# A sparse expert layer: routing moved into the attention ahead of it, rows in fixed regions, results written by token

**Profiler page.** How to read it: one execution, slowest core, us unless ns; L and a number is a source line. 1 busy time by engine, 2 the same in 40 slices (tenths; PEclk the granted TensorE clock), 3 DMA queues, 4 the chain that set the end, 5 groups by cost and what they waited for, 6 DMA issues and landing times. The chain is left out here.

```text
span 1509.9 us, 23242 instructions
## 1 busy us (share of the span) xinstructions
PE 1241.9 (82%) x7077; PEld 709.4 (47%) x7098; DVE 803.3 (53%) x2230; ACT 511.1 (34%) x1019; POOL 338.0 (22%) x533
## 2 busy tenths in 40 slices
PE   5279999999985999999999957898840899999960
PEld 4146666666652444444444423454420456566530
DVE  2267676676635776667666435544650333444352
ACT  2025555555561233223322213333410333333310
POOL 2333333333100000000000023323217700070025
PEclk9989999999996999999999977656965899999985
DMA  7866445444309400000000001111001211131112
GB/s 187 210 197 182 96 105 120 97 107 114 82 3 248 172 1 1 1 0 0 1 0 0 0 22 45 31 27 34 25 2 52 84 42 36 38 85 47 38 60 73
DMA packets 106171, 100.60 MB, mean 67 GB/s; under 512 B 16160, under 2 KB 99104, under 8 KB 103584
## 3 DMA queue, kind: packets, MB, share of 16 engines
q1 hardware_dynamic: 101984, 91.08, 23.5%
q0 software_dynamic: 4096, 8.40, 1.9%
HBM read 50.02 MB, written 41.94 MB: 61 GB/s over the span
## 5 line engine op out<-in xcount | busy, mean ns | idle before, releaser
L842 ACT ACTIVATE region<-bank 128x512 f32<-128x512 f32 x136 | 81.2, 597 | 237.5 <-PE bank L1580 237.4
L808 ACT ACTIVATE region<-bank 128x512 f32<-128x512 f32 x256 | 139.2, 596 | 63.0 <-PE bank L1447 62.5
L1182 DVE TENSOR_TENSOR region<-region,bank 128x512 f32<-128x512 f32 x136 | 93.4, 687 | 112.3 <-PE bank L1583 99.6
L1592 PE MATMUL bank<-region 128*128 128x512 f32 x272 | 140.6, 598 | 6.6 <-DVE region L1190 3.5
L1580 PE MATMUL bank<-region 128*128 128x512 f32 x272 | 140.9, 600 | 1.0 <-ACT region L833 0.8
L635 POOL TENSOR_SCALAR var_e<-mv 128x2 f32<-128x2 f32 (+1 forms) x40 | 9.0, 226 | 585.3 <-DVE mv L978 585.3
L1583 PE MATMUL bank<-region 128*128 128x512 f32 x272 | 139.4, 594 | 0.0
L1348 DVE COPY region<-bank 128x512 f32<-128x512 f32 x80 | 55.4, 692 | 150.7 <-PE bank L1744 150.7
L1023 DVE TENSOR_REDUCE nmax<-bank 128x2 f32<-128x512 f32 x128 | 88.1, 688 | 55.2 <-PE bank L1420 54.6
L1734 PEld LDWEIGHTS bank<-region 128*128 128x128 f32 x640 | 77.4, 191 | 40.1 <-issue 40.1
L1187 DVE TENSOR_TENSOR region<-region,bank 128x512 f32<-128x512 f32 x128 | 88.1, 688 | 13.0
(11 more groups left out here) (249 smaller groups left out, 2375.6 us busy)
## 6 DMA issues: line engine op xcount, KB each, us to landing
region<-own_q_scr SPq DMA_DIRECT2D x16, 768.0 KB, 6.0
region<-kc_scr SPq DMA_DIRECT2D x2, 3072.0 KB, 21.3
own_q_scr<-q_parts SPq DMA_DIRECT2D x32, 192.0 KB, 2.8
region<-own_k_scr SPq DMA_DIRECT2D x32, 192.0 KB, 5.5
region<-q_parts SPq DMA_DIRECT2D x96, 64.0 KB, 2.5
xs_dram<-yu SPq DMA_DIRECT2D x2, 2560.0 KB, 17.2
region<-xs_dram SPq DMA_DIRECT2D x80, 64.0 KB, 1.8
ys_dram<-region SPq DMA_DIRECT2D x80, 64.0 KB, 1.5
```

The source lines that it names most:

```text
L808: act.activation(PR_OWN[u % 4][:, i, :], tr_ps[i][:, :], ACT.Exp, scale=SCALE).then_inc(O.probs[i], 1)
L842: act.activation(hid_s[:, slot, :], gate_ps[slot][:, :], ACT.Silu).then_inc(f.s_ready, 1)
L1182: dve.tensor_tensor(hid_t[:, slot, :], hid_s[:, slot, :], up_ps[slot][:, :], ALU.mult)\
L1592: pe.matmul(y_ps[:, :], w_down, hid_h[:, 1 - slot, :], start=(u == 1), stop=(u == units))\
```

**Old kernel.**

| | us |
|---|---|
| median of 3 runs (lowest, highest) | 1507.63 (1507.32, 1511.72) |
| the profiled execution, its span | 1511.71, 1509.9 |
| PE busy | 1241.9 (82%) |
| DVE busy | 803.3 (53%) |
| ACT busy | 511.1 (34%) |
| POOL busy | 338.0 (22%) |
| granted TensorE clock, mean | 0.904 of full speed |
| one store of 512 KB to `out`, to landing | 2.6 |

**Task.**

```python
x = x + L1_xattn(layernorm(x), ctx)            # 16 heads of 8, 64 context rows per batch
# L1_ffn: T = 4096 tokens, H = 128, I = 512, E = 8, TOP_K = 2
h = layernorm(x).reshape(-1, H)
probs = softmax(h @ gate_w.T)
w, idx = top_k(probs, 2)
w = w / sum(w)                                  # of the two chosen
for each expert e:                              # g, u = split(h @ gate_up[e].T)
    acc += combine[:, e] * (silu(g) * u @ down[e].T)
x = x + acc
```

**Modification.** The logits of a chunk of two batches (one at the very end) are routed in eight parts, spread over the slots of the attention. Each expert owns a region of 4096 rows in DRAM. A row is 136 wide: 128 channels, two expert codes, two weights, two places. Four scatters per batch are issued in the attention steps. After attention a small table gives each of 71 tiles its expert and its first row; the tiles are written out one by one, with no loops. Each tile's result is scaled by the row's weight and scattered to its token's place for choice 0 or 1; padding rows go to a dump. At the end, plain loads bring both sets of results in, and VectorE adds them. The softmax over all experts is replaced by the exponential of the difference of the two best logits. SyncE's two kinds of transfers in an attention step change order.

```diff
-SH = -(-(HT * K1 + E1 - 1) // NBUF) * NBUF      # 40
-ST = 2 * SH                                     # 80
+SH = 40
+REGION = B * T
+ROW = 136
+ST = (B * T * K1 + E1 * (P - 1)) // P           # 71
+CHUNKS = [(b, b + 1) for b in range(0, B - 2, 2)] + [(B - 2,), (B - 1,)]
-CTX_FIRST, CTX_LAST = -2, B + 5
+CTX_FIRST, CTX_LAST = -2, B + 4
...
+    for c, bs in enumerate(CHUNKS[:-3]):
+        put(c, (bs[-1] + 5, 3), (2, 1, 1, 1, 1, 1, 1))
+    put(len(CHUNKS) - 3, (B + 2, 3), (3, 2, 2, 0, 1))
+    put(len(CHUNKS) - 2, (B + 3, 3), (4, 2, 2))
+    put(len(CHUNKS) - 1, (B + 4, 3), (8,))
+def scatter_batches(s):
+    if s > B + 2:
+        return {B + 3: [B - 5, B - 4, B - 3], B + 4: [B - 2, B - 1]}[s]
+    b = s - 8
+    return [b] if alive(b) else []
... SyncE: fill of the regions; loads and stores
-                             yu[:, 0:C].unsqueeze(1).broadcast_to([P, SH, C])).then_inc(S.xs_zeroed, 16)
+            sp.dma_start(xs_dram.rearrange("(a p) c -> p a c", p=P),
+                         yu[:, 0:ROW].unsqueeze(1).broadcast_to([P, E1 * NT + PADS, ROW])).then_inc(S.xs_filled, 16)
+            sp.wait_ge(S.scattered, 16 * 2 * NT)
+            sp.wait_ge(S.te_ready, 1)
+            for i in range(ST):
+                row = sp.value_load(row_of[0:1, i:i + 1], min_val=0, max_val=E1 * REGION + (PADS - 1) * P)
+                at_least(sp, S.x_taken, i - NBUF + 1)
+                at_least(sp, S.meta_ready, i - NBUF + 1)
+                sp.dma_start(tile_x[:, i % NBUF, :], xs_dram[bass.ds(row, P), :]).then_inc(S.tile_in[i % NBUF], 16)
+            for q in range(NBUF):
+                sp.wait_ge(S.written[q], 16 * len(range(q, ST, NBUF)))
+            for c in range(4):
+                sp.dma_start(first_y[:, 8 * c:8 * c + 8, :], y_rows[0, :, 8 * c:8 * c + 8, :]).then_inc(S.first_in[c], 16)
+                sp.dma_start(second_y[:, 8 * c:8 * c + 8, :], y_rows[1, :, 8 * c:8 * c + 8, :]).then_inc(S.second_in[c], 16)
... GpSimd: scatters in the attention's steps, then one per tile
+                for b in scatter_batches(s):
+                    pool.wait_ge(S.pos_ready, chunk_of(b)[0] + 1)
+                    for i in (2 * b, 2 * b + 1):
+                        for n in range(2):
+                            where = bass.IndirectOffsetOnAxis(ap=slot_no[:, n * NT + i:n * NT + i + 1], axis=0)
+                            pool.indirect_dma_start(out=xs_dram, out_offset=where, in_=xn_all[:, i, :], in_offset=None)\
+                                .then_inc(S.scattered, 16)
+            for i in range(ST):
+                q = i % NBUF
+                pool.wait_ge(S.y_ready, i + 1)
+                where = bass.IndirectOffsetOnAxis(ap=meta_i[:, q:q + 1], axis=0)
+                pool.indirect_dma_start(out=y_dram, out_offset=where, in_=tile_y[:, q, :], in_offset=None)\
+                    .then_inc(S.written[q], 16)
-            for i in range(NT):
-                for n in range(2):
-                    pool.indirect_dma_start(out=xs_dram[i // HT], out_offset=slots(i, n), in_=xn_all[:, i, :],
-                                            in_offset=None).then_inc(S.scattered[i // HT], 16)
-... (gathers of the results)
... VectorE: one chunk in eight parts, each `link` waits for its own end
+                if part == 0:
+                    first_max(logits)
+                    link(dve.tensor_copy(gap_c, best_c))
+                elif part == 1:
+                    pick(0)
+                elif part == 2:
+                    take(0)
+                    link(dve.scalar_tensor_tensor(out=others_c, in0=chosen_c[:, 0, :, :], scalar=-HUGE, in1=logits, op0=ALU.mult,
+                                                  op1=ALU.add))
+                elif part == 3:
+                    first_max(others_c)
+                elif part == 4:
+                    pick(1)
+                    dve.tensor_tensor(gap_c, best_c, gap_c, ALU.subtract).then_inc(S.gaps, 1)
+                elif part == 5:
+                    take(1)
+                    dve.tensor_tensor(sel..., ALU.add).then_inc(S.sel_ready, 1)
+                elif part == 6:
+                    dve.wait_ge(S.exps, c + 1)
+                    ... weights, 3 links
+                else:
+                    dve.wait_ge(S.side_full, SIDE_USE["K", c] + 1)
+                    ... rows in the regions, 3 links, pos_ready
... after attention: the table (13 links), then per tile
+            def meta(i):
+                q = i % NBUF
+                dve.wait_ge(S.tile_in[q], 16 * (i // NBUF + 1))
+                at_least(dve, S.written[q], 16 * (i // NBUF))
+                at_least(dve, S.y_ready, i - NBUF + 1)
+                row = tile_x[:, q, :]
+                link(dve.scalar_tensor_tensor(out=meta_t[:, q, :, :], in0=row[:, CODE:CODE + 2].unsqueeze(1).broadcast_to([P, 2, 2]),
+                                              scalar=code_of[:, i:i + 1],
+                                              in1=row[:, WEIGHT:WEIGHT + 4].rearrange("p (v n) -> p v n", v=2),
+                                              op0=ALU.is_equal, op1=ALU.mult))
+                link(dve.tensor_reduce(meta_s[:, q, :], meta_t[:, q, :, :], AX.X, ALU.add))
+                dve.tensor_scalar(meta_i[:, q:q + 1], meta_s[:, q, 1:2], dump[:, i:i + 1], None, ALU.max).then_inc(S.meta_ready, 1)
... ScalarE
-                act.activation(tile_y[:, q, :], y_ps[:, 0:P], ACT.Copy).then_inc(S.y_ready, 1)
+                act.activation(tile_y[:, q, :], y_ps[:, 0:P], ACT.Identity, scale=meta_s[:, q, 0:1]).then_inc(S.y_ready, 1)
... TensorE: ranks and counts of a chunk, in its slot
+                    pe.matmul(o[:, 0:E1 * n], tri[:, :], sel[:, 0:E1 * n], start=True, stop=False, skip_group_check=True)
+                    for d in range(1, n):
+                        pe.matmul(o[:, E1 * d:E1 * n], ones[:, :], sel[:, 0:E1 * (n - d)], start=False, stop=False,
+                                  skip_group_check=True)
+                    for j in range(n):
+                        last = pe.matmul(o[:, 32:40], ones[:, :], sel[:, E1 * j:E1 * j + E1], start=False, stop=(j == n - 1),
+                                         skip_group_check=True)
```

More of the change, by code:

```diff
@@ L172, in ctx_trans, with chunk_of, route_slots, put @@
     return (s - 2, 0) if k == 3 else (s - 3, k + 1)
+def chunk_of(b):
+    return next((c, bs.index(b)) for c, bs in enumerate(CHUNKS) if b in bs)
+def route_slots():
+    slots = {}
+    def put(c, first, counts):
+        part = 0
+        for i, n in enumerate(counts):
+            at = 4 * first[0] + first[1] + i
+            slots.setdefault((at // 4, at % 4), []).extend((c, part + j) for j in range(n))
+            part += n
+        assert part == PARTS
+    for c, bs in enumerate(CHUNKS[:-3]):
[3 more added lines that the diff above has]
+    put(len(CHUNKS) - 1, (B + 4, 3), (8,))
+    return slots
+ROUTE_AT = route_slots()
+def scatter_batches(s):
[3 more added lines that the diff above has]
+    return [b] if alive(b) else []
+def side_uses(s, k):
+    return ([("X", s - 5)] if k == 0 and alive(s - 5) else []) + ([("R", s - 5)] if k == 2 and alive(s - 5) else []) \
+        + [("K", c) for c, part in ROUTE_AT.get((s, k), []) if part == PARTS - 1]
+SIDE_ORDER = [x for s, k in ctx_slots() for x in side_uses(s, k)]
+SIDE_USE = {x: i for i, x in enumerate(SIDE_ORDER)}
 class CtxSignals:
@@ L234, in __init__ @@
         self.xn_ready = sem("s_xn_ready")
[L235 to L238, removed]
+        self.chain = sem("s_chain")
+        self.gaps = sem("s_gaps")
         self.exps = sem("s_exps")
-        self.chain = sem("s_chain")
         self.sel_ready = sem("s_sel_ready")
-        self.rank_ready = sem("s_rank_ready")
+        self.side_full = sem("s_side_full")
+        self.side_free = sem("s_side_free")
+        self.pos_ready = sem("s_pos_ready")
         self.te_ready = sem("s_te_ready")
-        self.pos_ready = sem("s_pos_ready")
-        self.xs_zeroed = sem("s_xs_zeroed")
         self.yu_zeroed = sem("s_yu_zeroed")
+        self.xs_filled = sem("s_xs_filled")
         self.xn_kept = sem("s_xn_kept")
-        self.scattered = [sem(f"s_scattered{h}") for h in range(2)]
-        self.first_in = sem("s_first_in")
+        self.scattered = sem("s_scattered")
+        self.meta_ready = sem("s_meta_ready")
+        self.written = [sem(f"s_written{k}") for k in range(NBUF)]
+        self.first_in = [sem(f"s_first_in{k}") for k in range(4)]
+        self.second_in = [sem(f"s_second_in{k}") for k in range(4)]
+        self.summed = sem("s_summed")
         self.x_taken = sem("s_x_taken")
@@ L400, in bass_two_layers @@
         tile_ht = region5[:, 6912:7936].rearrange("p (k n) -> p k n", k=2)
[L401 to L416, removed]
+        eq, key, others = (region3[:, 32 * k:32 * k + 32].rearrange("p (t e) -> p t e", e=E1) for k in range(3))
@@ new lines, in bass_two_layers @@
+        chosen = region3[:, 96:160].rearrange("p (n t e) -> p n t e", n=2, e=E1)
```

(190 more changed lines are left out.)

284 lines of the change are left out of this document (120 added, 164 removed).

**Predicted.** The prediction took TensorE to set the pace in the second layer's experts. It summed 1507.6 - 40 (gap) - 43 (tiles) - 22 (end) + 16 (attention) as 1405, took 1415 us, range 1382 to 1452.

**Outcome.** Change in run time: -4.8%.

The changed kernel takes 1437.53 us (median of 4 runs, 1434.55 to 1438.62), beside 1509.68 us for the kernel before: a ratio of 0.9517, 95% interval 0.9488 to 0.9545. The profiled execution has a span of 1434.7 us, 75.2 us shorter than before.

| stretch | before | after | difference |
|---|---|---|---|
| start to the first batch's attention added to X | 929.5 | 932.3 | +2.9 |
| to the last batch's add | 178.4 | 205.5 | +27.1 |
| to the first tile's gate product | 67.0 | 33.4 | -33.7 |
| to the last tile's store or scatter (80 tiles, 71 tiles) | 284.6 | 242.1 | -42.5 |
| to the end | 50.4 | 21.4 | -29.0 |

The account below looks back on a forecast made before the run.

Parts of the forecast that it names:

- the 10 us put on for indirect stores and table reads: Added to the summed 1405 us, giving 1415, since indirect stores and a table read per tile may each cost a little.
- Gap behind the attention: Between attention and second layer's experts: 62 us of routing and 64 scatters shrink to about 22 us, saving 40 us.
- Tiles: Second layer's experts: 71 tiles instead of 80 at 3.56 us each, about six loop turns dropped, saving 41 to 45 us.
- End: After the last store: plain loads replace gathers, 28 us instead of 50, saving 22 us.
- Attention: Attention steps: added routing mostly fits, but VectorE's stream order delays releases, costing 1 us a batch, 16 us.
- What was feared: Attention steps: routing work on VectorE and GpSimd holds up the steps; 16 us expected, 8 us or more each if slower.
- The way it would have ended slower: Routing and scatters hold each of 16 attention steps up by 8 us or more at half clock: 1531 us, chance 0.04.

**Why the prediction held in its total and failed in its attention term.**

The forecast was 1415 us, range 1382 to 1452; the kernel took 1437.5 us, faster as forecast and inside the range, but 22 us above the likeliest value. It is faster because the gap between attention and experts shrank by 33.7 us, the tiles by 42.5 and the end by 29.0, while the time up to the last attention add grew by 30. These four come from the two traces; of them, only the attention was taken apart by experiments.

The forecast's sum was wrong as a sum: 1507.6 - 40 - 43 - 22 + 16 is 1418.6, not 1405, and with the 10 us put on for indirect stores and table reads it would have been 1428.6. Of its four terms the tiles fit; the gap was taken 6 us too short and the end 7 us too long, which cancelled by luck; the attention was 14 us short.

**Gap behind the attention: forecast 40 us saved, 33.7 measured.** The forecast counted about 22 us from the last batch's first logit operation to the first tile, with four scatters. The logit operation is at 1146.43 and the first product at 1171.17, 24.7 us. But five batches, not one, were waiting: 20 scatters stood in GpSimd's queue from 1140.35, 1.27 us each, while the last slot numbers were ready at 1150.97 and the table at 1156.5. That queue set the end of the gap. With four scatters alone behind 1150.97, with the landing (2.3 us) and the load and turn of the first tile (4.0 us) as measured, the first product would have come at about 1161 (an estimate from these rows), 10 us earlier. So the size nearly fit by luck: the last batch's own routing took 4.5 us where the forecast had 10, and the queue that it left out took up the rest.

**Tiles: forecast 41 to 45 us saved, 42.5 measured.** This held: nine tiles fewer are about 31 us (an estimate at 3.44 us a tile, the loop's pauses left out), and the pauses between the loop's turns were 9.8 us, which are gone. The 71 tiles ran at one in 3.34 us with TensorE 100 us busy in 100; the scatter per tile (28.8 us of GpSimd in 100) and the three small VectorE steps per tile fit beside it.

**End: forecast 22 us saved, 29.0 measured.** The kind was right, plain loads in place of gathers; the size was not. The forecast had 17 us for the loads, at 248 GB/s, and 28 us in all. The loads took 13.7 us (1415.5 to 1429.2), the whole end 21.4 us, and loads and stores together ran at 297 GB/s; three of the four stores went under the loads and adds.

**Attention: forecast 16 us lost, 30 measured (2.9 ahead of the first add to X, 27.1 behind it).** This is the step that failed, in size and in mechanism. The forecast laid it on VectorE's stream, whose routing steps would delay releases, 1 us a batch; the place of the rows' turn and the clock were no part of it, since it took the steps as running at half clock already. Taking the routing and the scatters out of the steps left the attention at 200.7 us, beside 205.5 with them and 178.4 before the change, and the time, less the longer gap, changed by only 6 us. The main cause of the longer attention is the place at which TensorE turns (transposes) the normalized rows for the router. The change put it into the middle of a slot, soon behind the normalization, and TensorE stood still there for 17.7 us in 13 waits. With the turn moved to the end of the same slot, and nothing else changed, the kernel took 1416.2 us instead of 1437.5. With routing and scatters out of the way the same move was worth 52 us: attention 148.6 us instead of 200.7, granted clock 0.94 instead of 0.63, a step of 10.1 us at 2.4 GHz instead of 15.6 us at 1.2 GHz. In that pair TensorE stood still equally long (32.7 and 32.6 us) and was busy for 168 or 116 us. So the turn in mid-slot costs through the clock, not through its own waits. That these waits bring the clock down is read from the timelines: the two pauses stand right before its fall, in the kernel as changed (0.86 and 1.12 us) and in the one without routing and scatters (0.90 and 1.08 us).

"TensorE: Matmul & The Clock Gate" of the Trainium skill, in its section on HAM oscillation, describes a kernel in which the wait of each round sends the array back to 1.2 GHz, so that the next round starts cold. The trace agrees in that waits stood before the fall, for the queries and for the rows. It differs in that the clock did not come back in each round: in the kernel without routing and scatters it stayed at 0.50 from 952 to 1024 us, over more than four steps.

**What was feared did show, once the clock was up.** With the turn at the slot's end GpSimd's scatters cost 14 us, and VectorE's routing steps 23 us. Without the scatters TensorE's wait for the queries, which GpSimd cuts, fell from 25.3 to 11.5 us; by which waits the routing steps cost their part was not followed. In the kernel as changed they cost 6 us together, no more than the spread of the runs, in steps that ran at half clock for the most part.

**The way it would have ended slower** asked for 8 us more per step at half clock. The attention grew by 27.1 us from its first add to its last, 1.8 us for each of 15 steps. The steps already ran at half clock for long stretches before (15.15 us from add to add, and 15.6 after), so they had little further to fall.

The 10 us that the forecast added for indirect stores and table reads per tile were not needed: the tiles alone saved what was forecast without them.

What stays open: with the turn at the slot's end and neither routing nor scatters the attention (148.6 us, granted clock 0.94) is 30 us shorter than in the kernel before (178.4 us, 0.72). SyncE's new order has a share in it (put back in the changed kernel it cost 9 us), and so may the earlier places of the turn and the router product; this was not taken apart. Nor were the shares of the tiles and the end tested one by one.

**What to carry to other kernels.**

In a software pipeline whose pace TensorE sets, put an operation that depends on a fresh result of other engines behind the independent products of its slot, not ahead of them: one move of two transposes was worth 21 us here, more than the 16 us that the forecast gave to all routing and scatters in the attention. When work is folded into such a pipeline, read the granted clock by step before and after, since a short new pause can cost many times its length. And count what a queue still holds when the stage ends, not what the last item needs.

**What the runs showed of the hardware.**

- Two pauses of TensorE of 0.90 and 1.08 us, with 1.5 us between the starts of the products behind them, came before the clock fell from 2.4 to 1.2 GHz (0.86 and 1.12 us in the kernel as changed); in the kernel with the turn at the slot's end and neither routing nor scatters in its steps, ten steps with one pause of 0.89 to 1.03 us and shorter ones ran at 2.4 GHz, from 944 to 1048 us. With the turn in mid-slot a step at 1.2 GHz has TensorE busy for 14.14 of 15.58 us, and the clock was 0.50 from 952 to 1024 us.
- Two kernels that differ only in where two transposes stand had 0.63 and 0.94 of full speed over the attention.
- GpSimd issued a scatter of 128 rows every 1.27 us (0.96 us busy for most), whether 4, 20 or 64 were queued.
- The fill of 17.9 MB by one transfer landed in 70.8 us and held up nothing on TensorE: the last product of the first layer's experts began at 880.7 us, beside 880.3 before. The transfer issued behind it took 84.8 us to landing, 26.0 before.
